# A graph layer's gathered rows: one more tile taken from GpSimd, by SyncE's row loads; column buffers made fixed; a square root moved

### What does this kernel compute?

```python
h = relu(layernorm(x))                                  # 12500 x 64
msg = concat([h[src], edge_attr], axis=1)               # 200000 x 128
msg = relu(msg @ w1_0 + b1_0); msg = relu(msg @ w1_1 + b1_1); msg = relu(msg @ w1_2 + b1_2)
msg = layernorm(msg) * g1 + be1; msg = msg @ w1_o + b1_o
agg = segment_sum(msg, dst, 12500)
h2 = mlp(concat([h, agg, u], axis=1))                   # the same form, other weights
out = x + h + h2
```

### Which lines change?

In every eight groups of the loop there is now a second group with a tile that GpSimd does not gather (`OWN`, one tile): SyncE loads its 128 rows by 128 DMAs of one row each, 16 behind each load of attributes, into a buffer of its own (`own`), and GpSimd's neighbouring tile of that group goes there too. The two tiles of columns stay; their places are fixed now (`xcol[:, x, :]` with `x` 0 or 1 known when the program is built), where they were found by the loop's counter. ScalarE's square root goes from before the attributes' eviction to behind the eviction into `h1`.

```diff
+    OWN = I1 + 5
+    EACH = P // SLOTS
+    COLG = [I1 + 7, I1 + 15]
+    STEPS7 = [(0, 20), (20, 40), (40, 60), (60, 80), (80, 96), (96, 112), (112, 128)]
+    LISTS = [(0, 1), (1, 1), (0, 0), (1, 0)]
+    ACT_COLS = [STEPS7[r % SLOTS] + (r // SLOTS,) if r % SLOTS < 7 else None for r in range(15)]
+    DVE_COLS = [STEPS7[r % SLOTS] + (2 + r // SLOTS,) if r % SLOTS < 7 else None for r in range(15)]
...
     for m in range(TURNS):
-        HANDED[COLG + m * SLOTS] = (TILES - 2, TILES - 1)
+        HANDED[OWN + m * SLOTS] = (TILES - 1,)
+    for m in range(LOOPS):
+        for g in COLG:
+            HANDED[g + m * LOOP] = (TILES - 2, TILES - 1)
...
-        xcol = sb("xcol", [P, TURNS, P])
+        own = sb("own", [P, 2, 2, H])
+        xcol = sb("xcol", [P, 2, P])
...
# SyncE
-            with sp.Fori(33, GROUPS - 2, 2) as g:
-                load_attr(g, 1)
-                load_attr(g + 1, 0)
+            own_regs = [sp.alloc_register(f"own_row{c}") for c in range(EACH)]
+            with sp.Fori(0, LOOPS) as n:
+                for k in range(2):
+                    first = OWN + k * SLOTS
+                    for q in range(SLOTS):
+                        load_attr(n * LOOP + (first - 7 + q), (first - 7 + q) % 2)
+                        if q == 0:
+                            sp.wait_ge(s_tra, n * LOOP + (first - LOOP + 1))
+                        sp.reg_load(own_regs, own_src[0:1, bass.ds(n * 2 + k, 1), q * EACH:(q + 1) * EACH])
+                        own_rows = [sp.snap(r, min_val=0, max_val=N - 1) for r in own_regs]
+                        for e in range(EACH):
+                            p = q * EACH + e
+                            sp.dma_start(own[p:p + 1, k, 1, :], h_tab[bass.ds(own_rows[e], 1), :]).then_inc(s_own[k], 16)
...
# GpSimd
+                    beside_own = j == TILES - 2 and HANDED.get(g) == (TILES - 1,)
+                    to = own[0:n, (g - OWN) // SLOTS % 2, 0, :] if beside_own else hrow[0:n, g % SLOTS, j, :]
...
# ScalarE
-                            act.activation(xcol[H:P, bass.ds(m, 1), p:p + 1].rearrange("d o p -> d (o p)"),
+                            act.activation(xcol[LISTS[y][1] * H:(LISTS[y][1] + 1) * H, x, p:p + 1],
                                            node_in[H:P, bass.ds(col_rows[p - p0], 1)], ACT.Copy)
...
-                act.wait_ge(s_var, i + 2)
-                root_step(P, lo, hi).then_inc(s_root, 1)
                 if after:
                     act.wait_ge(s_trb, i + 2)
...
                     act.activation(h1[:, 0:n], ps_l1[:, 0:n], ACT.Relu, bias=bias1[:, 1:2]).then_inc(s_h1, 1)
+                act.wait_ge(s_var, i + 2)
+                root_step(P, lo, hi).then_inc(s_root, 1)
                 columns(1)
...
# VectorE
+                    if p0 == 0:
+                        dve.wait_ge(s_l0, i)
                     for p in range(p0, p1):
-                        last = nc.vector.tensor_copy(xcol[0:H, bass.ds(m, 1), p:p + 1].rearrange("d o p -> d (o p)"),
+                        last = nc.vector.tensor_copy(xcol[0:H, x, p:p + 1],
                                                      node_in[H:P, bass.ds(col_rows[p - p0], 1)])
...
# TensorE
+                    if owned is not None:
+                        m, count = owned
+                        pe.wait_ge(s_own[m], count)
+                        last = pe.transpose(ps_ta[:, (CPG - 1) * P:CPG * P],
+                                            own[:, m, :, :].rearrange("p t d -> p (t d)"), ident[:, :])
```

More of the change, by code:

```diff
@@ L62, in gnn_layer @@
     I2 = I1 + LOOPS * LOOP
-    COLG = I1 + SLOTS - 1
-    COLUMNS = [(0, 20), (20, 40), (40, 60), (60, 80), (80, 96), (96, 112), (112, 128)]
+    OWN = I1 + 5
[5 more added lines that the diff above has]
+    DVE_COLS = [STEPS7[r % SLOTS] + (2 + r // SLOTS,) if r % SLOTS < 7 else None for r in range(15)]
     COLS_MOST = 20
@@ L86, in gnn_layer, with columns_of @@
     for m in range(TURNS):
-        HANDED[COLG + m * SLOTS] = (TILES - 2, TILES - 1)
+        HANDED[OWN + m * SLOTS] = (TILES - 1,)
+    for m in range(LOOPS):
+        for g in COLG:
+            HANDED[g + m * LOOP] = (TILES - 2, TILES - 1)
+    def columns_of(steps, n, r):
+        if r < len(steps) and steps[r] is not None:
+            p0, p1, y = steps[r]
+            return p0, p1, n, LISTS[y][0], y
     def taken(g):
@@ L113, in gnn_layer, with source_row @@
         assert TURNS * P <= NBE * HALF * H
-        def source_row(r):
-            return hn[r:r + 1, :, :].rearrange("o a d -> o (a d)")[:, 0:TURNS * P].bitcast(i32).rearrange("o (m p) -> o m p", p=P)
-        col_src = [source_row(0), source_row(64)]
+        def source_row(r, c=0):
+            return hn[r:r + 1, :, :].rearrange("o a d -> o (a d)")[:, c * LOOPS * P:(c * LOOPS + (TURNS if r == 32 else LOOPS)) * P].bitcast(
+                i32).rearrange("o (m p) -> o m p", p=P)
+        own_src = source_row(32)
+        col_src = [source_row(r, c) for r, c in ((0, 0), (0, 1), (64, 0), (64, 1))]
         nat = sb("nat", [P, 2, CBLK, CHUNK], i32)
@@ L194, in gnn_layer @@
         s_hn, s_hnv = sem("s_hn"), sem("s_hnv")
+        s_own, s_ownix = [sem("s_own0"), sem("s_own1")], sem("s_ownix")
         s_colix, s_cold = sem("s_colix"), sem("s_cold")
@@ L253, in tiles, with tile_sources @@
             return t0, t0 + (t1 - t0) * 5 // 8, t1
-        def tile_sources(g, t):
+        def tile_sources(g, t, step):
             e0 = g * GROUP + (CPG - 1) * CHUNK
-            return src[e0:e0 + TURNS * SLOTS * GROUP].rearrange("(o m e) -> o m e", o=1, e=SLOTS * GROUP)[:, :, t:CHUNK:2]
+            return src[e0:e0 + LOOPS * LOOP * GROUP].rearrange("(o m e) -> o m e", o=1, e=step * GROUP)[:, :, t:CHUNK:2]
         block = ctx.enter_context(nc.Block())
@@ L371, in _ @@
             with nc.allow_non_contiguous_dma("every other value"):
-                for t in range(2):
-                    sp.dma_start(col_src[t], tile_sources(COLG, t)).then_inc(s_colix, 16)
-            with sp.Fori(33, GROUPS - 2, 2) as g:
-                load_attr(g, 1)
-                load_attr(g + 1, 0)
+                sp.dma_start(own_src, tile_sources(OWN, 1, SLOTS)).then_inc(s_ownix, 16)
+                for y, (c, t) in enumerate(LISTS):
+                    sp.dma_start(col_src[y], tile_sources(COLG[c], t, LOOP)).then_inc(s_colix, 16)
+            sp.wait_ge(s_ownix, 16)
+            own_regs = [sp.alloc_register(f"own_row{c}") for c in range(EACH)]
[11 more added lines that the diff above has]
+                            sp.dma_start(own[p:p + 1, k, 1, :], h_tab[bass.ds(own_rows[e], 1), :]).then_inc(s_own[k], 16)
+            for g in range(OWN - 7 + TURNS * SLOTS, GROUPS - 1):
+                load_attr(g, g % 2)
             g = GROUPS - 1
@@ L439, in gather @@
                 for j, n in taken(g):
+                    beside_own = j == TILES - 2 and HANDED.get(g) == (TILES - 1,)
+                    to = own[0:n, (g - OWN) // SLOTS % 2, 0, :] if beside_own else hrow[0:n, g % SLOTS, j, :]
                     pool.indirect_dma_start(
-                        out=hrow[0:n, g % SLOTS, j, :], out_offset=None, in_=table,
+                        out=to, out_offset=None, in_=table,
                         in_offset=bass.IndirectOffsetOnAxis(ap=indices(j)[0:n, :], axis=0)).then_inc(s_hg[g % SLOTS], 16)
@@ L508, in columns @@
                     if cols is not None:
-                        p0, p1, m = cols
+                        p0, p1, m, x, y = cols
                         half = (p1 - p0) // 2
                         for p in range(p0 + c * half, p0 + (c + 1) * half):
-                            act.activation(xcol[H:P, bass.ds(m, 1), p:p + 1].rearrange("d o p -> d (o p)"),
+                            act.activation(xcol[LISTS[y][1] * H:(LISTS[y][1] + 1) * H, x, p:p + 1],
                                            node_in[H:P, bass.ds(col_rows[p - p0], 1)], ACT.Copy)
@@ L525, in edge_iter @@
                 if cols is not None:
-                    p0, p1, m = cols
-                    act.reg_load(col_regs[0:p1 - p0], col_src[1][:, bass.ds(m, 1), p0:p1])
+                    p0, p1, m, x, y = cols
+                    act.reg_load(col_regs[0:p1 - p0], col_src[y][:, bass.ds(m, 1), p0:p1])
                     col_rows = [act.snap(r, min_val=0, max_val=N - 1) for r in col_regs[0:p1 - p0]]
@@ L531, in edge_iter @@
                     act.activation(h0[:, 0:n], ps_l0[:, 0:n], ACT.Relu, bias=bias1[:, 0:1]).then_inc(s_h0, 1)
-                lo, hi = RAW_T if isinstance(i, int) and i + 1 < RAWS else OUT_T, ALLT if mid else OUT_T
-                act.wait_ge(s_var, i + 2)
-                root_step(P, lo, hi).then_inc(s_root, 1)
                 if after:
@@ L548, in edge_iter @@
                     act.activation(h1[:, 0:n], ps_l1[:, 0:n], ACT.Relu, bias=bias1[:, 1:2]).then_inc(s_h1, 1)
+                lo, hi = RAW_T if isinstance(i, int) and i + 1 < RAWS else OUT_T, ALLT if mid else OUT_T
+                act.wait_ge(s_var, i + 2)
```

(33 more changed lines are left out.)

### What does the profiler show before the change?

One profiled execution on the slowest core, in us unless ns is written; L12 is line 12 of the kernel. 1 busy time (PEld: TensorE's weight loads), 2 busy tenths in 40 slices (PEclk: granted clock), 3 DMA queues, 4 the chain that ended last, 5 costly groups with the idle time before them and its releaser, 6 DMA issues.

```text
span 2040.4 us, 40976 instructions
## 1 busy us (share of the span) xinstructions
PE 1481.9 (73%) x7574; PEld 844.8 (41%) x7574; DVE 1574.1 (77%) x9178; ACT 974.5 (48%) x3641; POOL 1470.1 (72%) x1558
## 2 busy tenths in 40 slices
PE   1588887777767766667667667777777777788887
PEld 1245554344434433334334334444444444344444
DVE  7577776787788787788878878878878778887755
ACT  5245553445455455445454545545544545544433
POOL 7777777777777777777777777777777777777502
PEclk6699998989899999999999999889898898989988
DMA  6622225222222222222222222222222222222101
GB/s 191 125 58 59 58 58 55 56 54 53 54 53 53 58 51 55 54 53 53 54 53 53 53 54 58 53 54 53 53 53 52 53 59 48 58 53 63 41 21 43
DMA packets 171954, 118.82 MB, mean 58 GB/s; under 512 B 34531, under 2 KB 145500, under 8 KB 171708
## 3 DMA queue, kind: packets, MB, share of 16 engines
q0 software_dynamic: 48896, 50.12, 13.8%
q1 hardware_dynamic: 122668, 65.87, 12.1%
q10 hardware_dynamic: 144, 0.63, 0.1%
HBM read 106.68 MB, written 6.40 MB: 55 GB/s over the span
## 4 chain that ended last, share of the span: by engine, by line
DVE 43%; issue 18%; POOL 12%; DVEq 12%; PE 11%; ACT 2%; DMA 1%; POOLq 0%; ACTq 0%
DVE xcol L746 13%; POOL hrow L440 12%; DVE onehot L776 8%; DVE bn L721 7%; DVE cen L734 4%; DVE node_in L705 4%; DVEq L743 4%; DVEq L744 3%; DVEq L696 2%; PE l L946 2%; DVEq L776 1%; PE agg L981 1%; DVE st L730 1%; PE l L964 1%; DVE st L727 1%
## 5 line engine op out<-in xcount | busy, mean ns | idle before, releaser
L440 POOL DMA_INDIRECT hrow<-h_tab,src_tab x1488 | 1410.6, 948 | 453.3 <-issue 450.9
L746 DVE COPY xcol<-node_in x2304 | 343.3, 149 | 203.8 <-issue 172.8
L946 PE MATMUL l<-h,w 128*128 128x512 f32 x392 | 237.1, 689 | 293.5 <-ACT h L548 293.4
L776 DVE TENSOR_SCALAR onehot<-iota,dst_tab,rstd 128x64 f32<-128x64 f32 x1564 | 378.7, 337 | 1.4 <-issue 1.3
L531 ACT ACTIVATE h<-l,w 128x512 f32<-128x512 f32 x196 | 134.5, 686 | 442.6 <-PE l L973 388.8
L981 PE MATMUL agg<-onehot,cen 128*64 128x64 f32 x3128 | 224.5, 225 | 118.4 <-DVE onehot L776 118.1
L981 PEld LDWEIGHTS agg<-onehot,cen 128*64 128x64 f32 x3128 | 197.3, 138 | 158.4 <-DVE onehot L776 144.0
L946 PEld LDWEIGHTS l<-h,w 128*128 128x128 f32 x392 | 60.2, 193 | 455.3 <-ACT h L548 452.8
L512 ACT ACTIVATE xcol<-node_in x2304 | 237.9, 185 | 6.2
L964 PE MATMUL l<-xT,w 128*128 128x512 f32 x392 | 237.3, 692 | 0.0
L995 PE MATMUL l<-h,w 128*128 128x512 f32 x392 | 220.9, 646 | 0.1
(11 more groups left out here) (162 smaller groups left out, 1703.1 us busy)
## 6 DMA issues: line engine op xcount, KB each, us to landing
arow<-in_edge_attr_dram SPq DMA_DIRECT2D x195, 256.0 KB
hrow<-h_tab,src_tab POOLq DMA_INDIRECT x1488
node_in<-zeros SPq DMA_DIRECT2D x1, 3328.0 KB, 25.0
xn<-in_x_dram SPq DMA_DIRECT2D x3, 1024.0 KB, 10.3
h_tab<-hn SPq DMA_DIRECT2D x3, 1024.0 KB
out_dram<-hn SPq DMA_DIRECT2D x12, 256.0 KB, 2.1
nat<-in_src_dram SPq DMA_DIRECT2D x1, 768.0 KB
nat<-in_dst_dram SPq DMA_DIRECT2D x1, 768.0 KB
```

The lines of the kernel that those rows point to most:

```text
L440: pool.indirect_dma_start(out=hrow[0:n, g % SLOTS, j, :], out_offset=None, in_=table, in_offset=bass.IndirectOffsetOnAxis(ap=indices(j)[0: ...
L746: last = nc.vector.tensor_copy(xcol[0:H, bass.ds(m, 1), p:p + 1].rearrange("d o p -> d (o p)"), node_in[H:P, bass.ds(col_rows[p - p0], 1)])
L776: last = nc.vector.tensor_scalar(onehot[:, j, q, :], iota[:, :], dst_tab[:, bass.ds(i * CPG - CPG + q // 2, 1), q % 2:q % 2 + 1], rstd[:, ...
L946: pe.matmul(ps_l2[:, 0:m], wl2[:, :], h1[:, 0:m], start=True, stop=True).then_inc(s_l2, 1)
```

### How fast was the old version?

| | us |
|---|---|
| median of 3 runs | 2040.42 |
| lowest, highest | 2039.61, 2043.11 |
| the profiled execution's own time | 2042.25 |
| its span in the trace | 2040.4 |
| TensorE matmul busy | 1481.9 (73%) |
| VectorE busy | 1574.1 (77%) |
| ScalarE busy | 974.5 (48%) |
| GpSimd busy | 1470.1 (72%) |
| mean granted clock of TensorE | 0.926 |

### What did the forecast say?

VectorE was taken to set the loop, GpSimd just behind; 128 × 0.02 + 2 = 4.6 us less gives 76.6 us per eight groups, but the last gather caps the gain: 2040.4 − 22.5 = 2018 us, between 2009 and 2042.

### What happened to the run time?

The kernel needs nearly the same time, 0.19% less.

| | before | after |
|---|---|---|
| median of 20 runs, us | 2040.97 | 2038.15 |
| lowest, highest | 2038.09, 2046.36 | 2032.42, 2042.73 |
| ratio, 95% interval | | 0.9981 (0.9972 to 0.9990) |
| the profiled execution's own time, us | 2042.25 | 2034.01 |
| span of the profiled execution | 2040.4 | 2032.1 |

The kernel is faster by 0.19%, about 4 us; 2018 us was forecast. The runs after spread over 10 us, and the profiled one is among the quicker, so its stages add up to 8 us of gain where the medians show 3 to 4.

What follows compares the result with a forecast made beforehand.

Steps and rivals of the forecast that it cites:

- the price of the moved root: VectorE behind the group without columns: its 2.06 us stand goes if TensorE's chain no longer hangs on the square root.
- its alternatives: Copies gain nothing and only the wait goes: 18 × 2 us still covers the cap; neither helps: the time stays.
- the 22.5 us that the forecast asked of it: Gain allowed to the whole kernel, since the last gather comes only 22.5 us earlier; the loop could give 83 us.
- the upper end: 2042 us, top of the predicted range that starts at 2009 us.
- The copies: VectorE's column copies in the loop: a fixed target saves 0.02 us per copy, 128 × 0.02 per eight groups.
- The 81.2 us of the forecast: VectorE's time for eight groups before the change, from one statistics step without columns to the next.
- GpSimd's part: One gather of 62 goes per eight groups: 18 × 1.25 = 22.5 us less on GpSimd, 76.4 us per eight groups.
- the cap: End of the kernel: the last gather comes only 22.5 us earlier, so 2040.4 − 22.5 = 2018 us.
- The rival: SyncE issuing 128 single rows: at 0.7 us each a group takes 11.2 us, 2185 us; slower in all 0.13.

### Why was the prediction wrong?

**The main cause.** The forecast counted the moved square root as a gain, 2 us per eight groups; it is a loss of about 29 us, which eats nearly all that the other two parts gain. With the square root put back and the rest of the change left in, the kernel took 2009.3 us; the whole change took 2038.2 us. The move alone, made in the kernel before, made it 30.4 us slower (2071.4 us).

**How it costs.** VectorE needs the root before its reciprocal. In the old place ScalarE gave it as soon as the variance was there. In the new place it stands behind the eviction into `h1`, and that stands behind TensorE's sums and the next product, which wait for VectorE's previous iteration. In the loop VectorE sets the pace. Where it has columns to copy before the reciprocal, 3.4 to 4.1 us of work with the load of their source numbers, the detour is hidden: these seven steps are the same with the move and without, within 0.01 us. In the one group of eight without columns it isn't: the step out of it took 7.99 us with the move and 7.32 us without, 12 us over 18 rounds of eight groups. Nor is it hidden in the first five iterations, which the move made 9 us longer; what else bounds these was not looked into. But the iterations from there nearly to the loop, and those behind it, have no columns either and lost nothing (209.1 us against 209.2, and 126.6 both times): there TensorE is the busier engine, and VectorE waits for the root in time that it had to spare.

The late start was followed by another loss. SyncE's lists of source numbers, loaded as single values of four bytes, were issued from 338 us on, TensorE waited 10.7 us for the attributes behind them, and the loop began 22 us late. With the root put back the lists went out from 328 us on, the wait was 4.9 us and the loop began 6 us late; with the root moved but the lists loaded as whole runs it began 2.6 us late. So this part takes the move and the lists together. Why both at once cost more than the sum of each (6 us, and 9.5 us for the move alone in the kernel before) is not shown.

**The step that failed** is the price of the moved root. The forecast had it as 2 us gained per eight groups, had no term for what the change does ahead of the loop, and its alternatives let the move gain or do nothing, never cost. It cost 0.7 us per eight groups, and 16 of the 22.1 us by which the loop began late. The part ahead of the loop decided the time: the loop itself became 30.2 us shorter, more than the 22.5 us that the forecast asked of it, and 22.1 us had been lost before it began.

The 2 us came from a misread piece of the chain. The 2.06 us in which VectorE "stands" behind a group without columns was taken for a wait on TensorE's chain, held up by ScalarE's wait of 302 us for the variance. The profile had named it "issue", a wait for nothing that it shows, and it recurs once per 16 groups, not per eight: it is the turn of the loop, and it is still there after the change (2.11 us). ScalarE's 302 us were slack that bought VectorE an early root. The change cut them to 6 us, and VectorE's wait for the root rose from 4.3 to 139.4 us; of that, 14.7 us lie in the loop, which lost 12 us by the move.

That 2038 us lies within the stated 2009 to 2042 is luck: the upper end stood for a change in which neither part helps, and here two parts helped and the third took it back.

**The copies** were undersized and then partly lost. The forecast gave a copy 0.02 us; 0.035 us came (20 copies in 2.55 us, not 3.24), 4.5 us per 128 copies. But the load of source numbers into VectorE's registers took 0.22 us longer in seven of eight groups, 1.5 us. That leaves 3.0 us; with the root at its old place eight groups went from 79.89 to 77.55 us, 2.3 us. That the forecast's 2.6 us for the copies is close to this is luck too. (The 81.2 us of the forecast was one round that held a turn of the loop; the mean is 79.89.)

**GpSimd's part** was right in size and wrong as a cap. Its last gather came 21 us earlier (22.5 forecast), which gave nothing in the kernel as changed: with the row loads taken out of it, it took 2036.1 us, no slower. The end before did not hang on GpSimd: VectorE's last `cen` came 26 us behind the last gather (1947.0 against 1921.0). With the root put back the distance was 14 us (1914.4 against 1900.2). These 12 us of slack were left out of the cap, so 2018 us was no floor. In that setting the row loads are worth 17.5 us: with neither them nor the moved root, the fixed buffers alone, the kernel took 2026.8 us, and GpSimd set the pace of the groups behind the loop, 9.6 us.

**The rival**, SyncE as the bound, did not come about: the 16 row loads behind each load of attributes take it 6.5 to 6.9 us, 0.40 to 0.43 us each, somewhat above the "less than half" of 0.7 us held likelier, and with 1.1 us for the register load a group costs it about 9.2 us, just under VectorE's 9.8.

What stays open: why VectorE's register load of the same count of numbers grew by 0.22 us. It did so without the row loads too; its list had also moved to another row of SBUF, and no run isolated it.

### What carries over to other kernels?

Before an instruction is moved to spare an idle engine a wait, look at who reads its result and what stands between on the new place's queue: a wait on a slack engine may be the price of an early result on the busy one. The late result costs where its reader sets the pace and has no other work to do meanwhile; elsewhere the new wait stands in the trace and costs nothing, so price it stretch by stretch, also ahead of the loop. A piece named "issue" is not a wait for a neighbour; see first at which period it recurs. And when two parts each lift a different bound (here the copies and the row loads), a third that lowers the first again hides both, so time the parts one by one.

### What did the runs show of the hardware?

A copy of one column whose target address comes from a loop counter was issued every 0.162 us on VectorE, and every 0.127 us with a fixed target (the source address came from a register in both); the sequencer's register work before it fell from 93 to 57 ns.

Loading 16 or 20 numbers from one row of SBUF into VectorE's registers took 1315 or 1568 ns in neighbouring places, and 3817 or 4698 ns with a step of two: (1568 − 1315) / 4 = 63 ns and (4698 − 3817) / 4 = 220 ns per number. The Trainium skill, "DMA: Bandwidth & Descriptors", section "Latency and other measured facts", states a floor of about 600 ns for a tensor load; the loads here lie above it, as they should, but the step decides more than the floor does.

SyncE's DMAs of single four-byte values issued quickly only at first: the one of 2304 values took 0.94 us of the queue, the next four of 1152 each 3.3 to 7.7 us. As whole runs of 256 values the first took 0.89 us and each of the four about 0.7.

The turn of VectorE's hardware loop, whose body was 16 groups long, showed as a piece of "issue" of 2.06 us before and 2.11 us after; before, the step that held it was 2.35 us longer than the like step in the middle of the body (8.47 against 6.12 us).
